# A graph kernel on one core: another order of the vector and scalar work between its attention stage and its graph layers

## What was changed

Seven things change. The residual add of the last head goes from VectorE to GpSimd. The zeroing of `emb_w` goes from the attention block to the layers' block, with its own semaphore, and five buffers are laid out in another order. On ScalarE the first two casts of weights come ahead of the first square root. VectorE norms tiles 4 and 5 in step 0 and not ahead of it, and a pair of tiles is normed in one run (in steps 0, 2 and 4) and not in parts spread over two steps. The halves `h_hi`/`h_lo` are made four ahead of the steps and two in each of steps 0, 2 and 4. The split of `g` for step s + 1 comes last in step s, behind the norm. On TensorE and ScalarE the second half of a tile's transposes (`turn_x1(.., 1)`, `keep_x1(.., 1)`) comes behind the product of its step and not in the middle of it.

```diff
--- before.py
+++ after.py
@@ -608,10 +608,10 @@
         nt = sb("nt", [T, NT], I32)
         ntf = sb("ntf", [T, NT], F32)
         over = nbr.rearrange("p t n -> p (t n)").bitcast(F32)
-        kind = over[:, 2160:2160 + NT * 96].rearrange("p (t k) -> p t k", t=NT)
-        kinds_at = over[0:64, 3120:3120 + N]
-        deg = over[0:NT * R, 4380:4380 + T]
-        top_row = over[0:1, 4510:4510 + NT * R]
+        kind = over[:, 0:NT * 96].rearrange("p (t k) -> p t k", t=NT)
+        kinds_at = over[0:64, NT * 96:NT * 96 + N]
+        deg = over[0:NT * R, 2300:2300 + T]
+        top_row = over[0:1, 2430:2430 + NT * R]
         kind_col = sb("kind_col", [64, 1], F32)
         part = junk[0:NT * R].rearrange("q b n -> q (b n)").bitcast(F32).rearrange("q (s d) -> q s d", s=NT)
         top_col = sb("top_col", [NT * R, 1], F32)
@@ -760,9 +760,7 @@
                 if s == 5 and h == H - 2:
                     kinds_and_zeros()
             add(H - 2)
-            pool.wait_ge(nodes_read, 3)
-            pool.wait_ge(inv_out, 16 * NT)
-            nc.gpsimd.memset(emb_w[0:TY].bitcast(F32), 0.0).then_inc(kinds, 1)
+            add(H - 1)
 
         @block.scalar
         def _(act):
@@ -830,7 +828,7 @@
             def most():
                 dve.wait_ge(top_in, 16)
                 nc.vector.tensor_reduce(top[:], top_row, AX.X, ALU.max).then_inc(nodes_read, 1)
-                dve.wait_ge(nodes_read, 3)
+                dve.wait_ge(nodes_read, 1)
                 nc.vector.tensor_scalar(many[:], top[:], EXACT, None, ALU.is_gt).then_inc(nodes_read, 1)
 
             def weight_turned():
@@ -846,8 +844,8 @@
                 nc.vector.tensor_copy(kinds_at, kinds_at.bitcast(I32)).then_inc(dc, 1)
                 dve.wait_ge(dc, 4)
                 nc.vector.tensor_tensor(hot[:], kind[:, :, 0:TY],
-                                        ntf[:, :, None].to_broadcast([T, NT, TY]), ALU.is_equal).then_inc(nodes_read, 1)
-                nc.vector.tensor_scalar(hot_rows[0:64], kinds_at, kind_col[:], None, ALU.is_equal).then_inc(nodes_read, 1)
+                                        ntf[:, :, None].to_broadcast([T, NT, TY]), ALU.is_equal)
+                nc.vector.tensor_scalar(hot_rows[0:64], kinds_at, kind_col[:], None, ALU.is_equal)
 
             def best(u):
                 h, t = divmod(u, NT)
@@ -899,9 +897,6 @@
             most()
             divide(H - 2)
             divide(H - 1)
-            dve.wait_ge(shared, H)
-            at = res[:, :, (H - 1) * HD:H * HD]
-            nc.vector.tensor_tensor(at, share.rearrange("p m t f -> p (m t) f"), at, ALU.add).then_inc(res_added, 1)
 
         @block.tensor
         def _(pe):
@@ -1032,7 +1027,6 @@
 PIECES = len(TILES_OF[0])
 X1_GROUP = [0] * 3 + [1] * (NT - 5) + [2] * 2
 H_READY = [NT, 3 * NT, 5 * NT]
-LOW_AT = [([0, 1], []), ([], [2, 3]), ([2, 3, 4], [4]), ([], [5, 6]), ([5, 6], [7]), ([7, 8, 9], [8, 9])]
 
 
 def turns_of_layer(i):
@@ -1064,7 +1058,7 @@
         mv_b = sb("tail_mean_var", [T, 4, 2])
         ve_b = sb("tail_var_eps", [T, 4, 3])
         warm = sb("root_of_one", [T, 1])
-        emb_in = sem("emb_in")
+        emb_in = sem("emb_in"); emb_zero = sem("emb_zero")
         bias_in = sem("bias_in"); inv_in = [sem(f"inv_in{b}") for b in range(2)]
         w_in = [sem(f"w_raw_in{b}") for b in range(2)]
         w_hi_done = sem("w_hi_done"); w_lo_done = sem("w_lo_done")
@@ -1162,9 +1156,11 @@
                 for n in range(3):
                     mt = MTS[n * len(ROWS)]
                     pool.dma_start(bias[:, n, 0:mt], io[f"L1_gnn_b{n + 1}"].rearrange("(m p) -> p m", p=128)).then_inc(bias_in, 16)
+            nc.gpsimd.memset(emb_w[0:TY].bitcast(F32), 0.0).then_inc(emb_zero, 1)
             for j in range(2, len(W_STEPS)):
                 load_w(j)
                 if j == 2:
+                    pool.wait_ge(emb_zero, 1)
                     for c in range(3):
                         pool.dma_start(emb_w[c * 32:c * 32 + R].bitcast(F32), dram["emb"][c % 2]).then_inc(emb_in, 16)
 
@@ -1278,13 +1274,9 @@
                         aggregate(more, exact)
                     if s.i == 0:
                         pe.wait_ge(xt_kept, 8)
-                    def between():
-                        if layer is not None:
-                            turn_h(s.n, 2 * layer + 1)
-                        if head and more.r is None:
-                            turn_x1(3 + head, 1)
-
-                    product(s, between)
+                    product(s, lambda: turn_h(s.n, 2 * layer + 1) if layer is not None else None)
+                    if head and more.r is None:
+                        turn_x1(3 + head, 1)
                     chunk = halves_of_chunk(s.i)
                     if chunk and chunk[1] < 2:
                         turn_back(*chunk)
@@ -1359,45 +1351,38 @@
                 nc.scalar.activation(ve_b[0:w, c % 4, 1:2], ve_b[0:w, c % 4, 0:1], ACT.Sqrt).then_inc(tail_rooted, 1)
 
             nc.scalar.activation(warm[:], ident[0:T, 0:1], ACT.Sqrt)
+            split_w(STEPS[0])
+            split_w(STEPS[1])
             root_of_variance(0)
-            split_w(STEPS[0])
             for t in (0, 1):
                 keep_x1(t, 0)
                 keep_x1(t, 1)
             root_of_variance(1)
-            split_w(STEPS[1])
             for t in (2, 3):
                 keep_x1(t, 0)
                 keep_x1(t, 1)
             split_g(STEPS[0])
-            split_g(STEPS[1])
+            for t in range(4):
+                keep_h(t)
             for s in STEPS:
                 head, layer, chunk = s.i if s.i <= 6 else None, turns_of_layer(s.i), halves_of_chunk(s.i)
-                if head:
-                    keep_x1(3 + head, 0)
-                    if STEPS[s.i + 1].r is not None:
-                        keep_x1(3 + head, 1)
-                    if STEPS[s.i + 1].r is None:
-                        split_g(STEPS[s.i + 1])
-                if head == 0:
-                    keep_h(0)
-                    keep_h(1)
-                    root_of_variance(2)
                 if s.i + 2 <= LAST.i:
                     split_w(STEPS[s.i + 2])
+                if head is not None:
+                    if head % 2 == 0 and head < 6:
+                        root_of_variance(2 + head // 2)
+                        keep_h(4 + head)
+                        keep_h(5 + head)
+                    if head:
+                        keep_x1(3 + head, 0)
+                        if STEPS[s.i + 1].r is not None:
+                            keep_x1(3 + head, 1)
+                if layer is not None:
+                    keep_turned(s.n, 2 * layer)
+                if s is not LAST:
+                    split_g(STEPS[s.i + 1])
                 if head and STEPS[s.i + 1].r is None:
                     keep_x1(3 + head, 1)
-                if head == 2:
-                    root_of_variance(3)
-                if head == 4:
-                    root_of_variance(4)
-                if head is not None and head < 6:
-                    for t in LOW_AT[head][1]:
-                        keep_h(t)
-                if layer is not None:
-                    keep_turned(s.n, 2 * layer)
-                if s is not LAST and (head is None or head == 6):
-                    split_g(STEPS[s.i + 1])
                 if layer is not None:
                     keep_turned(s.n, 2 * layer + 1)
                 if chunk and chunk[1] == 2:
@@ -1514,29 +1499,22 @@
                 for stage in range(4):
                     first_norm(p, stage)
             split_w(STEPS[0])
+            split_g(STEPS[0])
             split_w(STEPS[1])
-            first_norm(2, 0)
-            split_g(STEPS[0])
-            split_g(STEPS[1])
-            for stage in range(1, 4):
-                first_norm(2, stage)
+            for t in range(4):
+                low_h(t)
             for s in STEPS:
                 head, layer, chunk = s.i if s.i <= 6 else None, turns_of_layer(s.i), halves_of_chunk(s.i)
-                if head and head < 6:
-                    split_g(STEPS[s.i + 1])
                 if s.i + 2 <= LAST.i:
                     split_w(STEPS[s.i + 2])
-                if head in (1, 3):
-                    for stage in range(3):
-                        first_norm(3 + head // 2, stage)
-                if head in (2, 4):
-                    first_norm(2 + head // 2, 3)
-                if head is not None and head < 6:
-                    for t in LOW_AT[head][0]:
-                        low_h(t)
+                if head is not None and head % 2 == 0 and head < 6:
+                    for stage in range(4):
+                        first_norm(2 + head // 2, stage)
+                    low_h(4 + head)
+                    low_h(5 + head)
                 if layer is not None:
                     low_turned(s.n, 2 * layer)
-                if s is not LAST and (head is None or head == 6):
+                if s is not LAST:
                     scale(STEPS[s.i + 1])
```

(14 more changed lines are left out.)

## The program it belongs to

```python
def rgcn_conv(h, src, dst, edge_type, w_rel, w_root, bias):
    xw = einsum('nd,rde->rne', h, w_rel)                      # 3 relations
    msg = xw[edge_type, src] * inv[dst, edge_type][:, None]   # inv = 1 / count of (dst, relation)
    return segment_sum(msg, dst) + h @ w_root + bias

x = layernorm(x + gat(x, src, dst))                           # relu inside gat
h = concat([x, node_emb[node_type]], -1)                      # 768 + 128 features
h = relu(rgcn_conv(h, ..., w_rel1, w_root1, b1))
h = relu(rgcn_conv(h, ..., w_rel2, w_root2, b2))
h = relu(rgcn_conv(h, ..., w_rel3, w_root3, b3))
x = layernorm(x + h)
```

## The kernel as it stood

| what | value |
|---|---|
| time, median of 3 runs | 2353.26 us (2351.44 to 2354.66) |
| the profiled execution: its own time | 2353.26 us |
| its span in the profile | 2351.1 us |
| PE busy | 2151.0 us (91%) |
| DVE busy | 1207.6 us (51%) |
| ACT busy | 786.0 us (33%) |
| POOL busy | 515.9 us (22%) |
| PE, 790 to 800 us | 54 matmuls, busy 9.21 us, granted clock 1.00 |
| DVE, 790 to 800 us | busy 9.83 us |
| PE, 820 to 830 us | 55 matmuls, busy 10.00 us, granted clock 1.00 |

### One profiled run, no edit

One profiled execution on the slowest core, in us unless ns is written; L12 is line 12 of the kernel. 1 busy time (PEld: TensorE's weight loads), 2 busy tenths in 40 slices (PEclk: granted clock), 3 DMA queues, 4 the chain that ended last, 5 costly groups with the idle time before them and its releaser, 6 DMA issues.

```text
span 2351.1 us, 29738 instructions
## 1 busy us (share of the span) xinstructions
PE 2151.0 (91%) x10896; PEld 1806.1 (77%) x10897; DVE 1207.6 (51%) x1846; ACT 786.0 (33%) x1071; POOL 515.9 (22%) x565
## 2 busy tenths in 40 slices
PE   4988856888887799999999999999999999999997
PEld 2544532333333799999999999999999899999997
DVE  7887779999977632323323522332322432334335
ACT  1133337888875411212212411211211321212212
POOL 1000016999997100000000100000100100000000
PEclk8999977999998899999999999999999999999998
DMA  1123323111110544334434424333434424345332
GB/s 51 50 93 100 115 94 103 33 34 34 34 36 28 150 136 106 96 87 108 112 90 109 112 73 106 105 96 93 115 98 115 120 71 114 102 115 143 108 93 78
DMA packets 190931, 214.97 MB, mean 91 GB/s; under 512 B 160498, under 2 KB 164057, under 8 KB 190789
## 3 DMA queue, kind: packets, MB, share of 16 engines
q1 hardware_dynamic: 170015, 108.58, 17.4%
q0 software_dynamic: 20032, 102.21, 14.6%
q10 hardware_dynamic: 767, 2.57, 0.3%
HBM read 182.51 MB, written 30.70 MB: 91 GB/s over the span
## 4 chain that ended last, share of the span: by engine, by line
PE 62%; DVE 3%; DMA 2%; ACT 1%; issue 1%; POOL 0%; ACTq 0%; DVEq 0%
PE banks L1218 32%; PE banks L1190 28%; DMA w_raw<-in_L_gnn_w_root_dram 2%; DVE w_lo L1449 1%; ACT w_hi L1324 1%; PE banks L1242 1%; DVE norm_stats L1421 0%; DVE res L1417 0%; PE banks L1260 0%; DVE tail_stats L1500 0%; DVE h_lo L1480 0%; DVE back L1498 0%; ACT accT L1353 0%; DVE g_lo L1471 0%; DVE h_lo L1442 0%
## 5 line engine op out<-in xcount | busy, mean ns | idle before, releaser
L1190 PE MATMUL banks<-ct_in,h_hi 125*128 125x416 f32 (+1 forms) x1710 | 604.4, 353 | 5.0 <-issue 5.0
L1190 PE MATMUL banks<-ct_in,h_lo 125*128 125x416 f32 (+1 forms) x1710 | 603.6, 353 | 0.0
L1218 PE MATMUL banks<-g_hi,w_hi 128*128 128x416 f32 (+1 forms) x1440 | 513.2, 356 | 6.4 <-DVE g_lo L1471 6.3
L1218 PE MATMUL banks<-g_hi,w_lo 128*128 128x416 f32 (+1 forms) x1440 | 511.2, 355 | 0.0
L1218 PE MATMUL banks<-g_lo,w_hi 128*128 128x416 f32 (+1 forms) x1440 | 507.4, 352 | 0.0
L1449 DVE TENSOR_TENSOR w_lo<-w_raw,w_hi 128x768 fp32r<-128x768 f32 (+1 forms) x228 | 227.8, 1000 | 437.8 <-ACT w_hi L1324 437.7
L1157 POOL DMA_DIRECT2D w_raw<-in_L_gnn_w_rel_dram x171 | 92.0, 538 | 1140.6 <-DVE w_lo L1449 1131.4
L1324 ACT CAST w_hi<-w_raw 128x768 fp32r<-128x768 f32 (+1 forms) x228 | 197.9, 868 | 431.4 <-PE banks L1218 360.5
L1340 ACT CAST g_hi<-gs 128x416 fp32r<-128x416 f32 (+3 forms) x180 | 97.4, 541 | 705.9 <-DVE gs L1459 705.9
L1190 PEld LDWEIGHTS banks<-ct_in,h_hi 125*128 125x128 f32 x1710 | 322.9, 189 | 8.7 <-issue 5.4
L1190 PEld LDWEIGHTS banks<-ct_in,h_lo 125*128 125x128 f32 x1710 | 324.0, 189 | 4.2
(11 more groups left out here) (206 smaller groups left out, 1510.8 us busy)
## 6 DMA issues: line engine op xcount, KB each, us to landing
w_raw<-in_L_gnn_w_rel_dram POOLq DMA_DIRECT2D x117, 384.0 KB, 4.3
ct_in<-s_ct SPq DMA_DIRECT2D x72, 610.4 KB
w_raw<-in_L_gnn_w_rel_dram POOLq DMA_DIRECT2D x54, 448.0 KB, 5.9
s_ct<-ct_stage SPq DMA_DIRECT2D x30, 610.4 KB
w_raw<-in_L_gnn_w_root_dram POOLq DMA_DIRECT2D x39, 384.0 KB, 4.4
w_raw<-in_L_gnn_w_root_dram POOLq DMA_DIRECT2D x18, 448.0 KB, 5.9
low_spread<-s_low SPq DMA_DIRECT2D x11, 610.4 KB
x_tile<-in_x_dram POOLq DMA_DIRECT2D x10, 375.0 KB, 9.0
```

What stands on the lines that cost most here:

```text
L1190: ins = nc.tensor.matmul(pb[0:rows, PA, 0:s.w], a, b, start=j == 0, stop=j == len(pairs) - 1)
L1218: ins = nc.tensor.matmul(pb[:, m, 0:s.w], a, b, start=s.first and j == 0, stop=s.last and j == len(parts) - 1)
```

## Timing with the edit

Slower: a run takes 0.77% more time than it did.

The changed kernel is slower. Its median is 2368.69 us (2367.12 to 2376.71) beside 2353.9 us for the kernel before (2351.44 to 2354.66), four runs each. The ratio, with the further runs of both kernels, is 1.0077, 95% interval 1.0057 to 1.0096. On 2353.9 us that is +18.1 us (13.4 to 22.6). The forecast was 2364 us with a range up to 2370; the ratio puts the changed kernel at 2372. The direction was right and the size was not.

A forecast was written before the change was run, and what follows sets the result against it. In the hand-over from attention to the graph layers, TensorE waits for VectorE and ScalarE. First aggregation +12 us, the add's 0.8 and casts' 1.7 contained, less about 1 back: +11 us, 2364 us, between 2357.5 and 2370.

The forecast's parts named there:

- the residual add moved to GpSimd costs 0.8 us: End of the attention block: the last residual add takes 1.53 us on GpSimd, 0.82 on VectorE; +0.8 us with the hand-over.
- the two casts ahead of the root cost 1.7 us: Start of the layers, ScalarE: two weight casts delay the first square root from 755.88 to about 757.6, everything behind alike; +1.7 us.
- a burst of VectorE work in front of `g_lo` holds the next step: Steps 0, 2, 4: norm pair, low halves and (0, 2) weight split precede g_lo; 9 to 10 us against TensorE's 4.
- The walk through the steps: Head of the layers: step 1 starts near 787, step 3 near 806, step 5 near 816, first aggregation near 822, before 810.05.
- the 5.04 us that TensorE waits before the first aggregation are the load of the first count slab, and they swallow a part: Before the first aggregation: TensorE's readiness moves by 17 us, 5 us of slab-load slack swallow part; aggregation comes +12 us later.
- about 1 us comes back, as TensorE enters the aggregation at full clock: At the first aggregation: TensorE enters at full clock and not after a 5 us wait, so about 1 us comes back.

## Review

### Why the direction was right and the size was not

**The main cause.** Counted from the start of the layers' block, TensorE reached the first aggregation 75.8 us in and not 58.7. Of these 17.1 us, 14.9 come with the new order inside the seven steps of the head (the first steps of the layers): with that order alone the kernel took 14.6 us more (ratio 1.0062 to the kernel before; the whole change has 1.0077, +18.1 us) and reached the aggregation at 73.6. More than half of it is the place of the norms. With every norm put back where it was, and all else as changed, the aggregation came 8.8 us earlier, at 67.0, and the time fell to 1.0023 of the kernel before. In the changed kernel VectorE starts the norm of a pair only in the step that precedes its use, behind a weight split that waits for a load or for the product before. The chain of waits of the changed kernel shows it for step 1 (start us, us, what):

```profile
773.25 10.18 DMA w_raw<-in_L_gnn_w_root_dram
783.43 0.02 issue
783.45 0.95 ACT w_hi L1316
784.40 0.02 issue
784.42 1.09 DVE w_lo L1434
785.52 0.88 DVE res L1402
...
790.34 0.69 DVE x_more L1422
791.03 0.02 issue
791.06 0.84 ACT h_hi L1302
791.90 0.02 issue
791.92 1.83 DVE h_lo L1427 x2
793.75 0.51 DVE g_lo L1456
```

A norm that needed nothing but VectorE and one short root of ScalarE stood in VectorE's queue behind a weight block that took 10.18 us to land. TensorE had finished step 0 by then and waited 8.38 us for tile 4. The load itself was not what had changed: in the kernel before the same block took 8.7 us (764.98 to 773.65), but VectorE did the norm of tiles 4 and 5 meanwhile (done at 772.8). Ahead of step 3 the same happens by way of ScalarE:

```profile
807.52 0.20 ACT L1298 ACTIVATE norm_var_eps<-norm_var_eps 125x2 f32<-125x2 f32 x1 [5.51 <-DVE norm_var_eps L1412]
808.67 1.57 ACT L1302 CAST h_hi<-x_more 125x768 fp32r<-125x768 f32 x2 [0.95 <-DVE x_more L1422]
810.15 0.46 ACT L1307 COPY accT<-banks 128x375 f32<-128x375 f32 x1
```

The copy at 810.15 is of tile 5, whose first transposes had ended at 801.82. It stood behind a root and two casts that waited for the norm of tiles 6 and 7, and TensorE waited 4.92 us for it.

**The step "the residual add moved to GpSimd costs 0.8 us" was right.** From the last division's product to the next block the kernel took 1.97 us before and 2.75 us after.

**The step "the two casts ahead of the root cost 1.7 us" was too small, and half of its cause was missing.** The root came 3.0 us later (7.5 us after the block's start, not 4.5). The second weight block was cast at 763.13, 6.46 us after the block's start, where the forecast had both blocks landed 5.2 us after it. With the casts alone ahead of the root it came 2.4 us later. The other cause had no term at all: the zeroing of `emb_w`, 3.11 us on GpSimd, fell on VectorE's 0.17 us variance instruction and stretched it to 3.12 us. With the zeroing alone moved, the variance instruction took 3.13 us, the root came 3.0 us later and the first aggregation 3.9 us later. The two causes run side by side, so together they cost 3.0 and not 5.3 us. The Trainium skill, "SBUF — State Buffer", section "Who interferes with whom", says that a `tensor_scalar` of VectorE in a two-port mode and a GpSimd instruction exclude each other for the whole instruction, and that whoever comes first goes first. This trace agrees in what it shows: the memset began at 760.98, the variance instruction (a `tensor_scalar`) at 760.99, and they ended within 0.03 us of each other. Whether the instruction ran in a two-port mode, no view here shows.

**The step that failed: "a burst of VectorE work in front of `g_lo` holds the next step" named the wrong wait.** A burst there was, in steps 0, 2 and 4, 9.2 us long from the weight split to `g_lo` in steps 0 and 2, as forecast. But `g_lo` cost TensorE only 2.44 us in step 1; 8.38 and 4.92 us went to the norm, directly and through ScalarE's queue, because a tile's transposes stand ahead of each product. With the split of `g` put first in its step, and nothing else of the change undone, the aggregation came 6.1 us later still (81.9), as that split waits for a product and then kept the norm waiting.

**The walk through the steps was too fast, and this is the term that was mis-sized.** It reached the aggregation 6.0 us too early, since it priced a step of TensorE at the 4 us of its matmuls, where 5.5 us were measured at the least. The table counts from the start of the layers' block (the forecast put that start at 752.2) to the first product of a step:

| | forecast | measured |
|---|---|---|
| step 1 | 34.8 | 37.7 |
| step 3 | 53.8 | 56.1 |
| step 5 | 63.8 | 68.2 |
| first aggregation | 69.8 | 75.8 |

Of the 6.0 us missing, 1.3 are the later root. Another 1.6 lie in what leads to step 1. From step 1 to step 3 the kernel was 0.6 us faster than forecast. Then 2.1 us lie between steps 3 and 5. The forecast gave these two steps 10 us, as a VectorE burst of 9 to 10 us against 4 us of TensorE for each step (21 matmuls at 0.18 us). But there TensorE set the distance itself: a step from start to start takes 5.5 us even at full clock (steps 4 and 5, 819.40 to 824.90), since two groups of transposes with a copy of ScalarE between them stand between two products. And the product of step 3 ran partly at the low clock and took 5.2 us (812.79 to 817.99). The last 1.6 us lie between step 5 and the aggregation, where such transposes and copies stand too.

The clock has a share in this. After the long waits TensorE's matmuls start 0.35 us apart at first, and later 0.19:

```profile
794.88 0.55 PE L1214 MATMUL banks<-g_hi,w_lo 128*128 128x418 f32 x1
795.23 0.55 PE L1214 MATMUL banks<-g_lo,w_hi 128*128 128x418 f32 x1
...
821.20 0.36 PE L1214 MATMUL banks<-g_hi,w_hi 128*128 128x418 f32 x1
821.39 0.35 PE L1214 MATMUL banks<-g_hi,w_lo 128*128 128x418 f32 x1
```

The granted clock was 0.50 between 794.5 and 797.8 us and 1.00 between 820 and 830, so these are the levels of 1.2 and 2.4 GHz. The product of step 1 took 5.8 us (794.40 to 800.17), where that of step 4 took 4.1 at full clock (819.40 to 823.49). Over the whole head TensorE was busy 4.0 us longer than in the kernel before, which the forecast had at nothing; the other 13.1 us are longer waits. The Trainium skill, "TensorE: Matmul & The Clock Gate", section "Wait — 56ns, not 53.3ns?", puts matmuls of N columns N / 1.2 GHz apart at the low clock, which gives an estimate of 0.348 us for 418 columns; this trace agrees with 0.35.

**The step "the 5.04 us that TensorE waits before the first aggregation are the load of the first count slab, and they swallow a part" agrees with the runs.** No view names what ended this wait. But from the start of the slab's issue to the aggregation the kernel before took 45.2 us (764.85 to 810.05), with the zeroing alone moved it took 45.6 and with the casts alone first 45.9, with TensorE idle 6.1 and 5.9 us in front of it. There a later norm moved the slab load and with it the aggregation. In the changed kernel the head took longer than the load, and the slack was used up, as forecast.

**The step "about 1 us comes back, as TensorE enters the aggregation at full clock" was close in size, not in its reason.** The changed kernel entered it at the low clock too (granted 0.50 between 832.5 and 835.3 us), but left it sooner, and the first 20 matmuls took 1.04 us less (832.46 to 837.81 instead of 810.05 to 816.44). In all it took 2.1 us less from the first aggregation to the end. Where the other 1.1 us come from is open: all four kernels with the changed kernel's buffer places, add, casts and zeroing took 1538.5 to 1538.9 us for this stretch, all four without them 1540.9 to 1541.8, the one with the new head alone among these. No run separates these parts.

**What the time itself adds.** The terms of the trace give 0.8 + 17.1 - 2.1 = 15.8 us, inside the measured 13.4 to 22.6, where the forecast had 11: the walk lacked 6.0 us, and 1.1 us more came back than it said. The profiled executions differ by 20.3 us, because the attention took 4.5 us more in that of the changed kernel. The kernel before alone ran between 2350.3 and 2364.0 us in 33 further executions, so three runs within 3.2 us of each other were a poor guide to the width of a range.

**What stays open.** With all norms put back, the aggregation comes at 67.0 us, against 62.6 in the kernel before with the zeroing alone moved. These 4.5 us belong mostly to the order of the halves of h, the split of g and the second halves of the transposes together (the place of the first casts differs as well). The trace shows 6.60 us of wait for `g_lo` in step 1 there, so the burst that the forecast blamed does cost something once the norms are ahead. No run separates these parts.

### What to carry to other kernels

In a queue that runs in order, work that needs nothing should stand ahead of work that waits for a load or for another engine's last product; moving ready work behind such a wait can cost much of the wait (here 8.4 us of TensorE), and it can come back through a third engine's queue (here 4.9 us). Putting back one such block alone may do little more than uncover the next wait, as it did here in step 1 (6.6 us). When walking a new order through, take the distance from step to step out of the trace (here 5.5 us), not the sum of its matmuls (4.0 us), and look for every wait ahead of the product, not only the one that the code puts in it. Before moving a memset to GpSimd's free time, look at what VectorE runs just then, small instructions too.

### What the runs showed of the hardware that was not expected

GpSimd's memset of 67 x 3584 numbers (3.11 us) held a VectorE `tensor_scalar` on 125 x 2 numbers until it ended, 3.12 to 3.13 us instead of 0.17, in the changed kernel and again when the memset alone was moved. With the memset in the attention block that instruction took 0.17 us. A weight block of 448 KB landed 10.18 us after its issue, in the time in which the count slab was being loaded, and the same block 8.7 us after its issue in the kernel before; the median over the whole changed kernel for blocks of that size and matrix is 6.0 us. That the slab is the cause was not tested.
